# Early-fusion transformer layer on one core: other engine orders, other queues for the first loads

## The chip, the cores and the metric

The kernel runs on one core of one Trainium2 chip. The metric is the device time of one execution in microseconds (us). One execution was also recorded by the profiler; its rows are what the prediction argues from.

## The reference, cut to what matters

Sixteen images of 36 patches, each with a text of 77 rows, go through one layer. E is 256, there are 16 heads, and the feed-forward part has 1024 inner columns.

```python
tok = einsum('bnd,de->bne', patches(x), W) + b              # D = 768
h = layernorm(concat([cls, tok]) + pos) * gamma + beta      # 37 rows an image
h = concat([h, txt], axis=1)                                # 114 rows an image
h = h + attn(layernorm(h))      # latent attention, causal, keys and values from one latent of 128
h = h + ffn(layernorm(h))       # down(silu(gate(x)) * up(x))
# each of gate, up, down: the input is rounded to 8 bits by its row's maximum,
# the weights to -1, 0, 1 by the mean of their absolute values
```

## The kernel before, in words

The work goes by pairs of images, 0 to 7. For a pair `i` and an image `x` of it, each helper issues one step on one engine, and each engine's program is a list of such calls written out by hand, with semaphores between the engines. An engine runs its list strictly in order, so a step that waits holds back all that stands behind it. What changes is the order of these lists (GpSimd from L434, ScalarE from L620, VectorE from L933, TensorE from L1374) and the loads.

Embedding. `embed(t)` (L1155) multiplies twelve blocks of patches by the weights and adds a bias by a product with the identity. Tiles 0 and 1 hold one pair each; tiles 2 to 5 hold three images each (`TRIPLE`, 111 rows): tiles 2 and 3 the first and second images of pairs 2 to 4, tiles 4 and 5 those of pairs 5 to 7. ScalarE gathers a triple tile's patches (`gather_patches`, L522). VectorE takes statistics (`embed_stat`, `embed_aggr`), centres (`embed_centre`) and normalises (`embed_norm`), GpSimd takes the root (`embed_root`). The bias of the triple tiles lies in `rows3`, is loaded by L344 and L345 in pieces of 37 rows and one of ten, and is made ready by `ready_bias3` (L749) on VectorE. The tokens of a triple tile go from `tokn` into `h` by DMAs on SP (`place_tokens`, L320), two an image, and `ln1_stat` (L785) of a later pair waits for them by `ld_tok`.

Attention of a pair: `ln1_stat`, `ln1_aggr`, `ln1_norm` on VectorE with `ln1_root` on GpSimd; `transpose_xn`, `project_q`, `project_lat`, `project_k`, `project_v` on TensorE, each emptied by ScalarE (`evac_xnT`, `evac_q`, `evac_lat`, `evac_k`, `evac_v`). For each image: `scores` (TensorE, L1274), `row_max` in two halves (VectorE, L809), `split_max` (GpSimd), `transpose_max`, `scores_T`, `add_max` (TensorE) with `evac_max` (ScalarE), `exp` in two halves (ScalarE), `values` in two halves (TensorE), `evac_yT`, `transpose_y`, `attn_sum` and `attn_out` (VectorE), `residual` (GpSimd).

Feed-forward of an image: `ln2_stat`, `ln2_aggr`, `centre`, `input_max`, `input_step`, `input_inverse`, `input_round` on VectorE with `ln2_root` and `input_scales` on GpSimd; `transpose_fx` and `evac_fxT`; twice `gate` (TensorE), `tanh` (ScalarE), `gate` (VectorE), `up` (TensorE), `up` (VectorE, the hidden product); `hidden_max` and three small steps, `quant` (ScalarE), `transpose_hid` in two halves, `evac_hT`, `down`, `ffn_out` and `store` on SP.

The weights of the feed-forward part come in three loads of 1 MB. `sum_abs` sums their absolute values (gate and up on ScalarE, L612, down on VectorE, L912), `sum_weights` (TensorE, L1209) adds up over the partitions, `weight_scales` (VectorE) makes the factors, `round_weights` (ScalarE) and `ternary` (VectorE) round each matrix.

The loop `Fori(2, 7)` has five rounds on each engine. A round holds the feed-forward part of pair `i - 2` or `i - 1`, the end of the attention of pair `i - 1` and the attention of pair `i`, all interleaved. Steps before and after it are written out.

Loads. SP issues in this order: embedding weights (768 KB), patches of pair 0 (303 KB each pair), the rows of bias, position, gamma and beta (404 KB), query weights (256 KB), attention weights (640 KB), patches of pair 1, gate and up weights (1 MB each), patches of pairs 2 to 4, the pieces for `rows3` (242 KB), down weights (1 MB), the text of pairs 2 to 7 (924 KB), patches of pairs 5 to 7. ScalarE issues the identity, the text of pair 0, five small loads of constants and the text of pair 1. `ready_earlier` and `ready_copies` (VectorE) wait for all the constants.

PSUM: the banks `G_ps` and `U_ps` serve the feed-forward part and the embedding of tiles 1 to 5, `M0` and `M1` the attention's small products, `S_ps` the scores.

## Time and profile before

| | |
|---|---|
| median of 3 runs | 251.65 us (251.33 to 680.68) |
| the profiled execution | 251.18 us, span 249.3 us |
| busy: TensorE, its weight loads | 217.3 us (87%), 156.0 us |
| busy: VectorE, ScalarE, GpSimd | 175.8, 143.0, 67.7 us |
| mean granted clock of TensorE | 0.95 |

The highest of the three runs stands far off the other two, and no other number rests on it. In the trace PE is TensorE's matmul, PEld its weight load, DVE VectorE, ACT ScalarE, POOL GpSimd; SPq and ACTq are the DMA issues of SyncE (SP) and ScalarE. `<-` names what ended an engine's idle time.

### The profile page before, as it was taken

The page shows a single profiled execution, that of the slowest core. Times are in us where ns is not written, and L with a number is a line of the kernel's source. Part 1 is how long each engine was busy: PE and PEld are TensorE (multiplying, and loading weights), DVE is VectorE, ACT ScalarE, POOL GpSimd, SP SyncE. Part 2 cuts the span into 40 slices and gives each one's busy share as a digit, 9 for nine tenths or more (in the row PEclk, how much of TensorE's full clock was granted, in tenths as well). Part 3 has the DMA queues.
Part 4 walks back from the last instruction along what each step waited for, and adds up shares of the span by engine and source line. Part 5 has one row for each costly group of instructions (what it writes and reads, how often), then busy time and mean ns, then how long its engine had stood idle before and what let it go on. Part 6 is the DMA issues. An engine that isn't in the chain of part 4 may idle for free.

```text
span 249.3 us, 7371 instructions
## 1 busy us (share of the span) xinstructions
PE 217.3 (87%) x2772; PEld 156.0 (63%) x2772; DVE 175.8 (71%) x411; ACT 143.0 (57%) x209; POOL 67.7 (27%) x208
## 2 busy tenths in 40 slices
PE   7678289897789999999999999999999988947773
PEld 2457167775567587668757876776678566524562
DVE  0162037819979878887888798788878897984940
ACT  2035207477447577576758576766667585564341
POOL 5030002305841153033404231531144054213000
PEclk9999859999999999999999999999999999995955
DMA  6996750000000001000000000010000000000101
GB/s 210 310 395 213 205 159 14 20 21 0 4 22 18 3 12 32 0 0 19 19 0 0 26 11 0 0 37 0 0 19 19 0 3 3 21 20 0 39 0 39
DMA packets 8847, 11.92 MB, mean 48 GB/s; under 512 B 1407, under 2 KB 6815, under 8 KB 8829
## 3 DMA queue, kind: packets, MB, share of 16 engines
q1 hardware_dynamic: 8071, 11.27, 14.2%
q10 hardware_dynamic: 758, 0.42, 0.6%
q8 instruction: 11, 0.18, 0.3%
q14 instruction: 7, 0.06, 0.1%
HBM read 9.36 MB, written 1.87 MB: 45 GB/s over the span
## 4 chain that ended last, share of the span: by engine, by line
PE 58%; ACT 10%; SPq 8%; DVE 8%; issue 6%; DMA 6%; POOL 3%; DVEq 0%; POOLq 0%; ACTq 0%
PE GU_ps L1363 6%; PE M L1324 5%; DMA rows<-tok_rows 5%; PE GU_ps L1371 5%; PE S_ps L1289 5%; SPq L344 4%; PE GU_ps L1355 4%; PE GU_ps L1347 4%; PE M L1235 4%; PE S_ps L1298 4%; ACT hT L609 3%; PE GU_ps L1168 3%; ACT hq L604 3%; PE M L1253 3%; DVE nmax L814 3%
## 5 line engine op out<-in xcount | busy, mean ns | idle before, releaser
L814 DVE TENSOR_REDUCE nmax<-S_ps 114x8 f32<-114x912 f32 x32 | 33.9, 1100 | 1.4 <-PE S_ps L1289 1.2
L574 ACT ACTIVATE prob<-S_ps 114x912 f32<-114x912 f32 x32 | 28.9, 928 | 9.3 <-PE S_ps L1314 9.3
L400 POOL TENSOR_TENSOR nmax_p<-nmax,ones 114x16 bf16<-114x16 f32 x16 | 4.2, 264 | 84.0 <-DVE nmax L814 84.0
L599 ACT ACTIVATE th<-GU_ps,xs 114x512 f32<-114x512 f32 x29 | 19.9, 687 | 10.4 <-PE GU_ps L1347 9.4
L881 DVE TENSOR_TENSOR hid<-ga,GU_ps 114x512 f32<-114x512 f32 x29 | 19.7, 681 | 5.1 <-PE GU_ps L1355 4.8
L1168 PE MATMUL GU_ps<-w_emb,pat 128*111 128x256 f32 (+1 forms) x60 | 16.4, 431 | 7.8 <-DVE rows L751 4.5
L875 DVE SCALAR_TENSOR_TENSOR ga<-th,GU_ps 114x512 f32<-114x512 f32 x29 | 19.4, 670 | 3.0 <-ACT th L599 2.8
L1363 PE MATMUL GU_ps<-ident,hq 114*128 114x114 f32 x120 | 16.2, 279 | 4.2 <-ACT hq L604 3.9
L1324 PE MATMUL M<-prob,vone 114*32 114x114 f32 x512 | 18.5, 266 | 1.4 <-ACT prob L574 1.1
L887 DVE TENSOR_REDUCE hs<-hid 114x1 f32<-114x1024 f32 x16 | 19.3, 1208 | 0.3
L604 ACT ACTIVATE hq<-hid,hs 114x1024 f32<-114x1024 f32 x16 | 18.4, 1152 | 1.2 <-DVE hs L901 1.2
L1168 PEld LDWEIGHTS GU_ps<-w_emb,pat 128*111 128x111 f32 (+1 forms) x60 | 11.7, 200 | 11.8 <-issue 6.9
L1355 PE MATMUL GU_ps<-wu,fxT 128*114 128x512 bf16 x58 | 18.0, 392 | 1.0 <-DVE hid L881 0.8
L581 ACT COPY yT<-M 128x456 f32<-128x456 f32 x16 | 8.6, 538 | 17.7 <-PE M L1324 17.6
L1347 PE MATMUL GU_ps<-wg,fxT 128*114 128x512 bf16 x58 | 17.9, 390 | 0.8 <-ACT fxT L592 0.7
L609 ACT ACTIVATE hT<-GU_ps 128x912 bf16<-128x912 f32 x15 | 14.0, 933 | 6.8 <-PE GU_ps L1363 6.8
L1363 PEld LDWEIGHTS GU_ps<-ident,hq 114*128 114x128 f32 x120 | 12.6, 147 | 7.9 <-issue 7.0
L568 ACT COPY maxT<-M 128x456 bf16<-128x456 bf16 x16 | 8.6, 535 | 15.5 <-PE M L1308 15.4
L1324 PEld LDWEIGHTS M<-prob,vone 114*32 114x32 f32 x512 | 11.4, 109 | 9.1 <-issue 8.0
L1298 PE MATMUL S_ps<-qT,kT 32*114 32x114 f32 x512 | 17.1, 269 | 0.0
L1289 PE MATMUL S_ps<-kT,qT 32*114 32x228 f32 x256 | 16.3, 367 | 0.8 <-ACT kT L554 0.8
L1298 PEld LDWEIGHTS S_ps<-qT,kT 32*114 32x114 f32 x512 | 14.2, 174 | 3.5 <-issue 2.7
(163 smaller groups left out, 464.0 us busy)
## 6 DMA issues: line engine op xcount, KB each, us to landing
pat<-patches SPq DMA_DIRECT2D x8, 303.0 KB, 9.8
out<-res SPq DMA_DIRECT2D x16, 112.0 KB
wg_f<-w_gateT SPq DMA_DIRECT2D x1, 1024.0 KB, 11.9
wu_f<-w_upT SPq DMA_DIRECT2D x1, 1024.0 KB, 13.9
wd_f<-w_downT SPq DMA_DIRECT2D x1, 1024.0 KB, 12.6
h<-txt SPq DMA_DIRECT2D x1, 924.0 KB
w_emb<-tok_w SPq DMA_DIRECT2D x1, 768.0 KB, 5.5
attn<-w_attn SPq DMA_DIRECT2D x1, 640.0 KB, 9.0
```

The lines of the kernel that those rows point to most:

```text
L574: act.activation(prob[0:T, 2 * n:2 * n + 2].rearrange("p g c t -> p g (c t)"), S_ps[0:T, 2 * n:2 * n + 2, 0:4 * T], ACT.Exp).then_inc(s_pr ...
L599: act.activation(th[0:T, x, n], bank[0:T], ACT.Tanh, scale=xs[0:T, x, 2:3]).then_inc(s_th, 1)
L604: act.activation(hq[0:T, x], hid[0:T, x], ACT.Copy, scale=hs[0:T, x, 4:5], bias=MAGIC).then_inc(s_hq, 1)
L609: act.activation(hT[:, x].rearrange("p (b k) t -> p b (k t)", b=2), banks[:, :, 0:IK // 2 * T], ACT.Copy, bias=-MAGIC).then_inc(s_hT, 1)
L814: dve.tensor_reduce(nmax[0:T, x, p * 2 * HPB:(p + 1) * 2 * HPB].rearrange("p (j c) -> p j c", j=2), S_ps[0:T, p * 2:p * 2 + 2, 0:HPB * T]. ...
L1168: pe.matmul(EMB_PS[t][0:r], tile[:, k], w_emb[:, k], start=k == 0, stop=False)
L1289: mm = pe.matmul(S_ps[0:T, j, f * 2 * T:(f + 1) * 2 * T], qT[row(j), f, x * T:(x + 1) * T], kT[row(j), :, f, x * T:(x + 1) * T], start=Fal ...
L1298: mm = pe.matmul(S_ps[0:T, j, c * T:(c + 1) * T], kT[row(j), c % 2, c // 2, x * T:(x + 1) * T], qT[row(j), c // 2, x * T:(x + 1) * T], sta ...
L1324: mm = pe.matmul(YT_ps[at:at + COL, hd // HPB], vone[0:T, x, hd], prob[0:T, hd % 8 // 2, hd // 8 * 2 + hd % 2], start=True, stop=True)
L1347: mm = pe.matmul(bank[0:T], fxT[:, x, k], wg[:, k, n * HALF:(n + 1) * HALF], start=k == 0, stop=k == EK - 1)
L1355: mm = pe.matmul(bank[0:T], fxT[:, x, k], wu[:, k, n * HALF:(n + 1) * HALF], start=k == 0, stop=k == EK - 1)
L1363: mm = pe.transpose(banks[:, half, k * T:(k + 1) * T], hq[0:T, x, at * P:(at + 1) * P], ident[0:T, 0:T])
```

## The change

- **Loads.** The embedding weights come in three loads of 256 KB, each with its semaphore, and `embed(0)` waits for each third as it needs it. The patches of pair 0 and the `rows` loads go from SP to the head of ScalarE's queue. The `rows3` loads go from SP to the end of ScalarE's queue, and each piece of 37 rows is cut into 36 and 1. The text of pairs 2 to 7 is cut into 64 and 13 rows.
- **Waits.** `ln1_stat(2, ...)` waits for the token copies of pair 2 alone (4 of 24) and later pairs for the other 20.
- **Banks.** Tiles 2 and 4 of the embedding use `G_ps` instead of `U_ps`.
- **Orders.** The lists of all four engines are in another order, with other waits between TensorE's steps. The loop now begins at `transpose_fx(i - 2, 0)`, which stood at the end of the round before. Each step is issued as often as before, except for warm-up matmuls: 8 instead of 11.

```diff
-        EMB_PS = (M1[:, 0:E], U_ps[:, 0:E], U_ps[:, 0:E], U_ps[:, 0:E], U_ps[:, 0:E], U_ps[:, 0:E])
+        EMB_PS = (M1[:, 0:E], U_ps[:, 0:E], G_ps[:, 0:E], U_ps[:, 0:E], G_ps[:, 0:E], U_ps[:, 0:E])
...
-        N_TOK = 2 * GROUP * 32
+        N_TOK = 2 * 32, (BATCH - 2 * WHOLE - 2) * 32
...
+                    landed = ld_tok[0 if n // 2 == WHOLE else 1]
...
-            sp.dma_start(w_emb[:], tok_w.rearrange("(k p) e -> p k e", p=P)).then_inc(ld_emb, 16)
-            load_patches(0, ld_pat[0])
-            sp.dma_start(rows[0:FULL], tok_rows[0:FULL]).then_inc(ld_row, 16)
-            sp.dma_start(rows[FULL:ROWS], tok_rows[FULL:ROWS]).then_inc(ld_row, 16)
+            for m in range(EMB_PARTS):
+                k = slice(m * PK // EMB_PARTS, (m + 1) * PK // EMB_PARTS)
+                sp.dma_start(w_emb[:, k], tok_w.rearrange("(k p) e -> p k e", p=P)[:, k]).then_inc(ld_emb[m], 16)
...
-            for m in range(GROUP):
-                sp.dma_start(rows3[m * IMG:(m + 1) * IMG], tok_rows[0:IMG, 0:2]).then_inc(ld_row3, 16)
-            sp.dma_start(rows[ROWS:TRIPLE, 2:4], tok_rows[0:TRIPLE - ROWS, 2:4]).then_inc(ld_row3, 16)
             load_ffn(2, wd_f, w_downT, IK)
...
+            act.dma_start(pat[:, 0], patches[0]).then_inc(ld_pat[0], 16)
+            act.dma_start(rows[0:FULL], tok_rows[0:FULL]).then_inc(ld_row, 16)
+            act.dma_start(rows[FULL:ROWS], tok_rows[FULL:ROWS]).then_inc(ld_row, 16)
             act.dma_start(ident[:], identity).then_inc(ld_ident, 16)
...
+            for m in range(GROUP):
+                for a, b in ((0, NPATCH), (NPATCH, IMG)):
+                    act.dma_start(rows3[m * IMG + a:m * IMG + b], tok_rows[a:b, 0:2]).then_inc(ld_row3, 16)
...
             evac_wq(0)
+            evac_wq(1)
             sum_abs(0, wg_f, wg)
-            evac_wq(1)
+            sum_abs(1, wu_f, wu)
             evac_xnT(0)
...
-            ready_halves()
+            ready_earlier()
             ready_bias()
-            ready_earlier()
-            ready_copies()
             embed_stat(0)
...
             ready_bias3()
+            sum_abs(2, wd_f)
+            weight_scales()
             row_max(0, 0, 0)
             row_max(0, 0, 1)
...
```

TensorE's new list from the first projection to the loop, and one round of the loop:

```python
project_q(0); project_lat(0); project_k(0); project_v(0); sum_weights(); scores(0, 0)
embed(2); transpose_max(0, 0); scores_T(0, 0); add_max(0, 0)
embed(3); values(0, 0, 0); values(0, 0, 1); scores(0, 1); transpose_y(0, 0); transpose_xn(1)
embed(4); transpose_max(0, 1); scores_T(0, 1); project_lat(1); add_max(0, 1); project_q(1); project_k(1)
values(0, 1, 0); values(0, 1, 1); scores(1, 0)
embed(5); transpose_max(1, 0); scores_T(1, 0); add_max(1, 0); transpose_y(0, 1); project_v(1); scores(1, 1)
values(1, 0, 0); values(1, 0, 1)
with pe.Fori(2, PAIRS - 1) as i:      # waits left out
    transpose_fx(i - 2, 0); transpose_y(i - 1, 0); transpose_xn(i); gate(i - 2, 0, 0); up(i - 2, 0, 0)
    project_q(i); gate(i - 2, 0, 1); transpose_max(i - 1, 1); scores_T(i - 1, 1); up(i - 2, 0, 1)
    transpose_fx(i - 2, 1); add_max(i - 1, 1); project_lat(i); gate(i - 2, 1, 0); project_k(i)
    up(i - 2, 1, 0); values(i - 1, 1, 0); gate(i - 2, 1, 1); up(i - 2, 1, 1); scores(i, 0)
    values(i - 1, 1, 1); transpose_hid(i - 2, 0, 0); transpose_hid(i - 2, 0, 1); project_v(i)
    transpose_y(i - 1, 1); transpose_max(i, 0); scores_T(i, 0); add_max(i, 0); down(i - 2, 0)
    transpose_hid(i - 2, 1, 0); values(i, 0, 0); transpose_hid(i - 2, 1, 1); values(i, 0, 1)
    scores(i, 1); down(i - 2, 1)
```

VectorE's round now begins with `attn_out(i - 1, 0)`, `row_max(i - 1, 1, 1)`, `gate(i - 2, 0, 0)`, `up(i - 2, 0, 0)`, the input steps of `(i - 2, 1)`, and ends with `ln1_norm(i + 1, ...)`, `row_max(i, 1, 0)`, `ffn_out(i - 2, 1)`, `attn_sum(i, 0)`. ScalarE rounds the three weight matrices after `evac_k(0)`, after `exp(0, 0, 1)` and after `gather_patches(4)`. After the loop `attn_sum(7, 1)`, `input_round(7, 0)` and `attn_out(7, 1)` stand ahead of or among the steps of `hidden_max(6, 1)` on VectorE, `transpose_fx(7, 0)` and the first gates of pair 7 ahead of `transpose_hid(6, 1, ...)` on TensorE, and `quant(6, 1)` and `evac_hT(6, 1)` behind `tanh(7, 0, 0)` and `tanh(7, 0, 1)` on ScalarE.

## Rows read from the trace of the kernel before

**Rows 1.** Windows: start:end us, PE PEld DVE ACT POOL busy, PEclk, DMA, GB/s.

```profile
0.00:20.00 20.00, 15.23 (x59) 9.01 (x60) 6.60 (x20) 5.17 (x7) 5.97 (x26) 1.00 0.91 306
...
0.00:31.82 31.82, 21.12 (x114) 13.67 (x115) 7.77 (x23) 9.60 (x15) 5.97 (x26) 0.97 0.80 262
31.82:37.50 5.68, 5.68 (x18) 4.19 (x18) 1.89 (x3) 0.00 (x0) 0.53 (x2) 0.57 0.54 172
37.50:70.51 33.01, 29.36 (x456) 22.65 (x453) 23.25 (x54) 20.91 (x26) 12.97 (x24) 1.00 0.05 12
70.51:94.10 23.59, 22.24 (x330) 15.91 (x328) 20.67 (x48) 15.77 (x25) 6.94 (x22) 1.00 0.06 16
94.10:186.58 92.48, 90.06 (x1328) 65.42 (x1328) 77.67 (x185) 63.34 (x96) 27.69 (x88) 1.00 0.04 10
186.58:249.30 62.72, 48.89 (x532) 34.17 (x532) 44.54 (x103) 33.33 (x48) 13.65 (x46) 0.86 0.05 14
```

**Rows 2.** Timeline of SP's DMA issues: start us, us, queue, line, what.

```profile
4.79 0.50 SPq L317 DMA_DIRECT2D wu_f<-w_upT  x1
...
6.80 11.09 SPq L344 DMA_DIRECT2D rows<-tok_rows  x3
17.93 3.07 SPq L345 DMA_DIRECT2D rows<-tok_rows  x1
21.04 0.40 SPq L317 DMA_DIRECT2D wd_f<-w_downT  x1
```

**Rows 3.** Waits, whole span: us in total, times, longest.

```profile
DVE rows L751 <- DMA rows<-tok_rows: 10.6, 1, 10.6
...
DVE a_st L794 <- DMA h<-tokn: 6.1, 1, 6.1
ACT wqT L505 <- PE GU_ps L1182: 6.0, 1, 6.0
```

**Rows 4.** Timeline before the loop: start us, us, instruction, idle before.

```profile
3.49 0.36 ACTq L499 DMA_DIRECT2D ident_h<-consts  x1
...
11.65 0.18 DVE L731 TENSOR_SCALAR first_h<-first_h 32x114 bf16<-32x114 bf16 x1 [1.58 <-DMA ident_h<-consts]
...
18.87 0.53 ACT L532 COPY xnT<-M 128x456 f32<-128x456 f32 x1
...
26.33 1.04 PE L1289 MATMUL S_ps<-kT,qT 32*114 32x228 f32 x16 [0.84 <-ACT kT L554]
...
31.59 2.12 DVE L814 TENSOR_REDUCE nmax<-S_ps 114x8 f32<-114x912 f32 x2
...
37.30 0.36 PE L1308 MATMUL M<-ident_h,nmax_p 114*128 114x114 bf16 x4
...
59.73 2.84 PE L1168 MATMUL GU_ps<-w_emb,pat 128*111 128x256 f32 x12 [1.59 <-DVE embn L770]
...
70.51 0.36 PE L1338 MATMUL GU_ps<-ident,fq 114*128 114x114 f32 x2
```

**Rows 5.** Groups of instructions by line: busy us, mean ns, idle before.

```profile
L914 DVE TENSOR_REDUCE w_abs<-wd_f 128x1 f32<-128x2048 f32 x1 | 2.3, 2276 | 0.0
...
L614 ACT ACTIVATE wu<-wu_f 128x2048 bf16<-128x2048 f32 x1 | 1.9, 1917 | 0.0
```

**Rows 6.** DMA issues by tile: KB each, us from issue to landing.

```profile
wu_f<-w_upT SPq DMA_DIRECT2D x1, 1024.0 KB, 13.9
```

**Rows 7.** Waits of TensorE's weight loads in one round, 96.11 to 119.25.

```profile
PEld S_ps L1314 <- ACT maxT L568: 0.7, 1, 0.7
```

**Rows 8.** Timeline after the loop: start us, us, instruction, idle before.

```profile
221.00 1.22 DVE L887 TENSOR_REDUCE hs<-hid 114x1 f32<-114x1024 f32 x1
...
223.11 0.42 DVE L826 TENSOR_TENSOR y<-M,rsum 114x256 f32<-114x256 f32 x1
...
226.88 0.64 PE L1338 MATMUL GU_ps<-ident,fq 114*128 114x114 f32 x2 [1.02 <-ACT hT L609]
...
230.63 0.58 PE L1338 MATMUL GU_ps<-ident,fq 114*128 114x114 f32 x2
```

More of the change, by code:

```diff
@@ L190, in fusion_kernel @@
         ld_const = sem("ld_const")
-        ld_emb = sem("ld_emb")
+        ld_emb = [sem(f"ld_emb_{n}") for n in range(EMB_PARTS)]
         ld_row = sem("ld_row")
@@ L1151, in warm_up @@
                 pe.wait_ge(set_warm, 1)
-                for _ in range(11):
+                for _ in range(8):
                     pe.matmul(S_ps[:, 0], warm[:, 0:P], warm[:], start=True, stop=True)
@@ L1477, in _ @@
-                pe.wait_ge(s_v, i + 1)
-                transpose_max(i, 0)
                 pe.wait_ge(s_hid, i * 4 - 5)
                 up(i - 2, 1, 1)
-                add_max(i, 0)
+                scores(i, 0)
+                values(i - 1, 1, 1)
                 pe.wait_ge(s_ga, i * 4 - 4)
@@ L1485, in _ @@
                 transpose_hid(i - 2, 0, 1)
+                pe.wait_ge(s_yT, i * 2)
+                project_v(i)
                 pe.wait_ge(s_k, i * 2 + 2)
                 transpose_y(i - 1, 1)
-                values(i, 0, 0)
-                scores(i, 1)
+                pe.wait_ge(s_v, i + 1)
+                transpose_max(i, 0)
+                scores_T(i, 0)
+                add_max(i, 0)
                 pe.wait_ge(s_hT, i * 2 - 3)
                 down(i - 2, 0)
-                values(i, 0, 1)
@@ L1518, in _ @@
-                pe.wait_ge(s_ga, i * 4 - 2)
-                transpose_fx(i - 1, 1)
-                pe.wait_ge(s_q, i + 2)
-                project_k(i + 1)
-                values(i, 1, 0)
+            pe.wait_ge(s_hT, 10)
+            transpose_fx(5, 0)
+            pe.wait_ge(s_yT, 13)
+            transpose_xn(7)
+            pe.wait_ge(s_y, 12)
+            transpose_y(6, 0)
+            pe.wait_ge(s_fxT, 11)
+            gate(5, 0, 0)
+            pe.wait_ge(s_xnT, 8)
+            project_lat(7)
@@ L1523, in _ @@
+            pe.wait_ge(s_y, 13)
+            project_q(7)
+            pe.wait_ge(s_lat, 8)
+            transpose_max(6, 1)
+            pe.wait_ge(s_ga, 21)
+            gate(5, 0, 1)
+            scores_T(6, 1)
+            add_max(6, 1)
+            pe.wait_ge(s_res, 10)
+            up(5, 0, 0)
+            pe.wait_ge(s_q, 8)
+            project_k(7)
+            pe.wait_ge(s_ga, 22)
+            transpose_fx(5, 1)
+            pe.wait_ge(s_hid, 21)
+            up(5, 0, 1)
             pe.wait_ge(s_fxT, 12)
@@ L1524, in _ @@
             gate(5, 1, 0)
+            values(6, 1, 0)
             scores(7, 0)
             values(6, 1, 1)
+            pe.wait_ge(s_hid, 22)
+            up(5, 1, 0)
             pe.wait_ge(s_ga, 23)
@@ L1543, in _ @@
             scores(7, 1)
+            pe.wait_ge(s_hT, 11)
+            down(5, 0)
             pe.wait_ge(s_v, 8)
@@ L1551, in _ @@
             transpose_y(7, 0)
+            transpose_max(7, 1)
             pe.wait_ge(s_hT, 12)
             transpose_fx(6, 0)
-            transpose_max(7, 1)
+            down(5, 1)
             pe.wait_ge(s_fxT, 13)
```

493 lines of the change are left out of this document (232 added, 261 removed).

## The prediction

> **What bounds the kernel now.** I read the busy time by stages first, then the waits, the queue of SyncE (SP), the timeline of the start, and the end. The stages are cut at places that the changed kernel has too. In the rounds of the loop (70.51 to 186.58, five of them) TensorE is busy 22.2 of 23.6 us in the first and 90.06 of 92.48 us in the other four at full clock, so it idles only 0.6 us a round [rows 1]: the loop is bound by TensorE, with VectorE second (77.67 of 92.48). The slack lies at both ends. Up to 31.82 TensorE works 21.12 us; from 31.82 to 37.5 its granted clock is 0.57; from 37.5 to 70.51 it idles 3.65 us; after the loop it idles 13.8 of 62.72 us with the clock at 0.86 [rows 1].
>
> Why the start is slow is seen on SP's queue. The three 37-row loads of the bias rows of the triple tiles take 11.09 us to issue, the ten-row one after them 3.07 us, and the down weights are issued only at 21.04 [rows 2]. VectorE has the add on those rows (L751) at the head of its queue and sits 10.6 us behind it [rows 3]; the row maxima of the first image, whose scores end at 27.37, run at 31.59 [rows 4]. TensorE's next embedding waits for the same add. Later VectorE stands 6.1 us at the third pair's statistics, which wait until the tokens of two tiles with six images each way have landed [rows 3].
>
> **The profiled execution** took 251.18 us, 1.9 us more than its span of 249.3; the median of the runs shown is 251.65. The sum is made against 251.2.
>
> **The change, part by part.**
>
> *Loads and the way to the first scores.* The bias rows move to ScalarE's queue, the down weights follow the patches of three pairs at once. The first row of the stages gives 306 GB/s, so 6.12 MB had moved by 20.0 [rows 1]. The bytes up to the end of the down weights are 7.5 MB in the new order (sizes from the load list of the code); the missing 1.4 MB at the same or a slightly better rate take 4 to 5 us: they land at 24 to 25. The sum over them on VectorE is 2.28 us [rows 5], then the small matmul that adds these sums up, taken at 0.4: 24.8 + 2.3 + 0.5 = 27.6. That matmul now stands ahead of the first scores on TensorE, so the scores start at 27.6.
>
> The other chain to the scores: ScalarE now sums both gate and up weights before it empties the transposed input. The up weights landed at 4.79 + 13.9 = 18.7 [rows 2, 6]; with 0.25 MB more ahead I take 19.3. The sum takes 1.92 [rows 5] and 0.2 for reading its result, so the input is emptied from 21.4 on, where it was at 18.87: 2.5 us late. From there to the first scores' own products it took 7.5 us before (18.87 to 26.33) [rows 4]; the fold of the key and value weights, 1.6 us of it, now runs ahead: 5.9, so 27.3. Both chains meet within 0.3 us. Row maxima follow 1.4 us after the start of the scores: 29.0 against 31.59, a gain of 2.6.
>
> A third chain begins with a VectorE instruction that is now the first in its queue and waits for the constants. Before, they were there at 11.65, 8.2 us after the last of their loads was issued at 3.49 [rows 4]. Three loads now stand ahead of them on ScalarE's queue, at some 0.5 us each as on SP [rows 2]: 5.0 + 8.2 = 13.2. Before, it was 7.2 us from 11.65 to the evacuation of the transposed input at 18.87 [rows 4]; the bias add, done by then, now comes after the constants with its two matmuls, 1.0 more: 13.2 + 8.2 = 21.4. So the third chain is level with the second, and it decides from 13.2 us on. Bounds: 9 (the queues share evenly) and 18 (the queue falls back as far as the loads behind it on SP).
>
> The Trainium skill, "DMA: Bandwidth & Descriptors", section "Issuing engines are not separate DMA queues", says that loads issued from several engines run on the same 16 DMA engines and interleave, so that a second queue saves issue time only. By that rule the split of the first loads over two queues brings no byte earlier, and the constants stand behind 0.7 MB more; the trace fits it so far as the DMA engines are 0.80 busy on average up to 31.82. My sum takes nothing for the early stretch; by a belief in two independent queues it would be up to 3 us lower.
>
> *Edits priced at nothing.* Three warm-up matmuls fewer and embedding weights in three loads: TensorE waits for data there anyway, and the start of the first embedding sets none of the chains; without that cover an embedding's own 2.8 us [rows 4] bounds it on either side. Seven more issues on ScalarE, 0.36 us each as the one at 3.49 [rows 4], 2.5 in all, lie in the 6.0 us that it waits for the first fold [rows 3]; if they were held as SP's were, they would push the folds back, which is the second rival's price. The text in two loads of 64 and 13 rows: nothing waits for it. The same instructions run on the engines in every stage, so no busy time is added.
>
> *From the first scores to the loop.* The next embedding took 31.82 to 37.5, most of it at the lower clock of 1.2 GHz; at 2.4 GHz the twelve matmuls of its twin take 2.84 us (59.73) [rows 4], 3.3 with the bias: 2.3 us less, as no idle stretch as long as the one before 31.82 is left. So the transposed maxima come at 29.0 + 3.2 = 32.2 instead of 37.30, 5.1 earlier. From there to the transpose at 70.51 it took 33.2 us [rows 4]. Of the 3.65 us that TensorE idles in that stage [rows 1] I take 3 as gone: the third pair now waits for its own four token copies only, and two embeddings alternate between two banks, so one need not wait for the centring of the last. Between 0 and 4.5 are possible; new waits stand in the way of more, among them the rounding of the weights that ScalarE now does between its evacuations. The loop begins at 62.5 instead of 70.51: **-8.0**, bounds -1 (constants at 18) and -11.
>
> *The loop.* The work is the same; only waits can go. I walked one round of the new orders by hand with the durations of this trace. Five waits come out on TensorE: the second input transpose behind a gate on VectorE (0.2), the keys behind the latent's evacuation (0.3), the last up product behind the third hidden product (0.4), the transposed maxima behind the split on GpSimd (0.45), the values behind an exponential (0.4): 1.7 us. The fourth, as an example: the scores start 11.0 us into the round, their maxima can start 1.4 later, find VectorE at the fourth hidden product until 12.6 and take 2.1 (as at 31.59) [rows 4]; the split takes 0.7, so 15.4, where TensorE is free at 14.95. The old round has 1.2 us of such waits, the largest the 0.7 us of the weight load behind the transposed maxima [rows 7], and some 1.2 us of gaps at its waits. Errors of such a walk are of the size of the difference, and in it the VectorE queue runs with hardly a pause. I take -0.2 a round: **-1.0**, with -5.5 (waits and part of the gaps gone) and +7 (1.4 a round) as ends.
>
> *After the loop.* The last image's attention output, at 223.11, comes behind the hidden maximum of the sixth pair (1.2 us) and its scale [rows 8]; it now runs ahead of them. The last pair's first transpose no longer waits for the evacuation that ends at 226.8: it sat 1.02 us behind it at 226.88 [rows 8], and can now go some 4 us sooner. But the second image's transpose (230.63) still waits for that evacuation, which now comes after two tanh, and from there the end is one chain of gates, maxima, rounding and products at the lower clock. I take half: **-2.0**, ends -4 and +2.
>
> Sum: 251.2 - 8.0 - 1.0 - 2.0 = **240.2 us**.
>
> **Rivals.**
> 1. *The constants come late.* VectorE's first instruction holds everything behind it. With them at 18 the scores start 4.5 us later, TensorE idles from 17.5 on, and its clock falls as it did after the idle stretch before 31.82 (2.3 us): -8 becomes about -1, 247.2 us. For: 8.2 us for loads of a few kB. Against: less than 0.4 MB stood on that queue and it still landed before the attention weights.
> 2. *The loads do not get faster.* If SP or ScalarE is held at its issues again, the down weights land at 30 and the sum of the weights, now ahead of the scores, holds TensorE to 33: 5.4 us lost, 245.6. For: SP was held 14 us [rows 2]. Against: it was held at the 37- and 10-row loads, and the 128-row ones before took 0.5 each.
> 3. *The loop becomes VectorE's: slower.* The second half of a row maximum (1.1 us) and three small steps now stand ahead of the first gates, and the last up product stands ahead of the next scores on TensorE, so a late VectorE holds the attention too. With 2.5 us more a round: 251.2 - 8 + 12.5 - 2 = 253.7. It decides for slower than before from 2.0 us a round on, a period over 25.2. For: VectorE is 84% busy there. Against: it waits for TensorE in the rounds of before.
> 4. *The loop comes near TensorE's own work.* 1.1 us off each round and 3 off the end: 251.2 - 9 - 5.5 - 3 = 233.7.
>
> **How the numbers follow.** Forecast 0.66; rivals in order 0.08, 0.09, 0.07, 0.10. The range 233.5 to 247.5 holds the forecast's own bounds and rivals 1, 2 and 4. A measurement of this kernel tells about 2% from no change, 246.2 and 256.2 on this execution. Below 246.2 lie the forecast, rival 4, most of rival 2 and some of rival 1: 0.84. Slower by over 2% needs rival 3 at its worst: 0.05. The rest, 0.11.
>
> **What would show it.** Right: down weights issued before 15 and no issue on SP over a few us; row maxima of the first image at 28 to 30; clock 1.0 through the second embedding; the first input transpose of the feed-forward part at 61 to 64; a loop period of 22.7 to 23.2. Wrong: VectorE's first instruction after 14; a period over 23.5; the last chain no shorter than 62 us after the loop.

## The result and the profile after

The changed kernel takes 240.44 us, the median of four runs (239.83 to 241.28). Its time over that of the kernel before, undisturbed runs only (all four of this kernel, two of the kernel before), is 0.956, 95% interval 0.951 to 0.962: faster by 4.4%. The forecast was 240.2. The sum was nearly right, its terms were not. The profiled execution took 241.28 us with a span of 239.7. Cut at the same three places, in us, the terms are

| | before | after | gain | forecast |
|---|---|---|---|---|
| up to the loop | 70.51 | 65.88 | 4.6 | 8.0 |
| five rounds | 116.07 | 115.93 | 0.1 | 1.0 |
| after the loop | 62.72 | 57.89 | 4.8 | 2.0 |

The busy time by stages, after (start:end; length, then PE, PEld, DVE, ACT and POOL busy, PEclk, DMA share, GB/s), answers to [rows 1]:

```profile
0.00:33.31 33.31, 23.91 (x117) 15.67 (x117) 10.64 (x31) 11.44 (x17) 6.00 (x26) 0.95 0.98 274
33.31:36.43 3.12, 3.12 (x19) 2.43 (x16) 2.12 (x2) 2.54 (x3) 0.54 (x2) 1.00 0.20 76
36.43:65.88 29.45, 27.99 (x447) 21.67 (x446) 20.68 (x46) 15.92 (x21) 11.64 (x21) 1.00 0.05 11
65.88:89.37 23.49, 22.63 (x336) 16.62 (x333) 20.13 (x49) 16.19 (x25) 7.94 (x24) 1.00 0.06 16
89.37:181.81 92.44, 90.17 (x1330) 66.34 (x1329) 79.49 (x185) 63.01 (x96) 27.97 (x90) 1.00 0.03 10
181.81:239.70 57.89, 45.89 (x534) 31.82 (x532) 44.07 (x101) 33.23 (x48) 13.51 (x46) 0.93 0.05 16
```

The rounds are what they were: 0.57 us of idle TensorE a round against 0.6. The stage from the transposed maxima (36.43; 37.30 before) to the loop is 3.8 us shorter, the last stage 4.8 at a clock of 0.93 instead of 0.86. What comes ahead of the third embedding got longer, 33.31 against 31.82.

SP's queue after (start, us, queue, line, what), to hold against [rows 2]:

```profile
4.70 0.47 SPq L319 DMA_DIRECT2D wu_f<-w_upT  x1
5.21 1.44 SPq L316 DMA_DIRECT2D pat<-patches  x3
6.69 1.69 SPq L319 DMA_DIRECT2D wd_f<-w_downT  x1
8.43 13.92 SPq L346 DMA_DIRECT2D h<-txt  x2
```

The down weights are issued at 6.69 instead of 21.04, early as forecast. The long stop of SP has not gone: it stands now at the text (13.92 us), which nothing waits for soon. And the down weights still arrive late. VectorE's timeline, answering to [rows 3, 4]:

```profile
14.71 0.18 DVE L737 TENSOR_SCALAR first_h<-first_h 32x114 bf16<-32x114 bf16 x1 [14.71 <-DMA ident_h<-consts]
...
29.27 2.29 DVE L920 TENSOR_REDUCE w_abs<-wd_f 128x1 f32<-128x2048 f32 x1 [4.51 <-DMA wd_f<-w_downT]
...
33.45 2.12 DVE L820 TENSOR_REDUCE nmax<-S_ps 114x8 f32<-114x912 f32 x2 [0.76 <-PE S_ps L1295]
```

The constants were there at 14.71 (forecast 13.2), the down weights at 29.27 (24 to 25), and VectorE stood 4.51 us for them. TensorE, behind:

```profile
23.45 3.01 PE L1241 MATMUL M<-xnT,w_q 128*128 128x228 f32 x8
...
31.70 0.36 PE L1217 MATMUL GU_ps<-w_abs,ones 128*128 128x3 f32 x2 [1.62 <-DVE w_abs L920]
31.99 0.35 PE L1287 MATMUL S_ps<-const_h 32*114 32x328 bf16 x4
...
33.31 2.84 PE L1174 MATMUL GU_ps<-w_emb,pat 128*111 128x256 f32 x12
...
36.43 0.36 PE L1314 MATMUL M<-ident_h,nmax_p 114*128 114x114 bf16 x4
...
65.88 0.41 PE L1344 MATMUL GU_ps<-ident,fq 114*128 114x114 f32 x2
```

The first scores start at 31.99, 2.72 us after the landing: the sum over the weights, the small product, then the scores. The query product took 3.01 us, most of it at half clock (1.78 at full clock, in a run below). The third embedding took its 2.84.

### The profile page after: what moved, and what is told of

It is laid out like the page before. It is cut to its first block, busy times and chain, and to the rows that moved or that the text cites. A ratio compares the mean times of both kernels' runs of the same rounds, so it can differ in the third digit from the quotient of the medians.

```text
span 239.7 us, 7365 instructions
## 1 busy us (share of the span) xinstructions
PE 213.7 (89%) x2769; PEld 154.6 (64%) x2769; DVE 177.1 (74%) x411; ACT 142.3 (59%) x209; POOL 67.6 (28%) x208
## 4 chain that ended last, share of the span: by engine, by line
PE 66%; DMA 9%; DVE 8%; issue 6%; ACT 5%; SPq 2%; POOL 2%; POOLq 0%; DVEq 0%; ACTq 0%
DMA wd_f<-w_downT 9%; PE S_ps L1304 7%; PE S_ps L1295 6%; PE GU_ps L1377 6%; PE GU_ps L1353 5%; PE M L1330 5%; PE M L1241 5%; PE GU_ps L1361 5%; PE GU_ps L1369 3%; PE GU_ps L1174 3%; DVE nmax L820 3%; PE M L1232 3%; PE S_ps L1277 3%; PE M L1250 3%; PE S_ps L1287 2%
## 5 line engine op out<-in xcount | busy, mean ns | idle before, releaser
L820 DVE TENSOR_REDUCE nmax<-S_ps 114x8 f32<-114x912 f32 x32 | 34.5, 1099 | 5.8 <-PE S_ps L1295 5.7
L881 DVE SCALAR_TENSOR_TENSOR ga<-th,GU_ps 114x512 f32<-114x512 f32 x29 | 19.8, 682 | 5.4 <-ACT th L605 5.3
L405 POOL TENSOR_TENSOR h<-h,y 114x256 f32 (+1 forms) x16 | 11.8, 740 | 26.5 <-DVE y L832 26.5
L1377 PE MATMUL GU_ps<-wd,hT 128*114 128x256 bf16 x112 | 15.7, 286 | 0.0
L1241 PE MATMUL M<-xnT,w_q 128*128 128x228 f32 x64 | 15.5, 390 | 0.2
## 6 DMA issues: line engine op xcount, KB each, us to landing
wd_f<-w_downT SPq DMA_DIRECT2D x1, 1024.0 KB, 22.6
```

The costliest lines, as they stand in the source:

```text
L820: dve.tensor_reduce(nmax[0:T, x, p * 2 * HPB:(p + 1) * 2 * HPB].rearrange("p (j c) -> p j c", j=2), S_ps[0:T, p * 2:p * 2 + 2, 0:HPB * T]. ...
L881: dve.scalar_tensor_tensor(ga[0:T, x, n], th[0:T, x, n], 1.0, bank[0:T], ALU.add, ALU.mult).then_inc(s_ga, 1)
L1241: mm = pe.matmul(M1[:, f * 2 * T:(f + 1) * 2 * T], w_q[:, k, f * P:(f + 1) * P], xnT[:, k], start=k == 0, stop=k == EK - 1)
L1377: mm = pe.matmul(bank[0:T, 0:E], hT[:, x, k], wd[:, k], start=k == 0, stop=k == IK - 1)
```

## The experiments

The theory to test: the start is set by the down weights' landing, since their sum now stands ahead of the first scores; the loop stands at TensorE's own work; what follows the loop gained by order, and by TensorE's clock. Rivals: the constants at the head of VectorE's queue set the start; VectorE sets the loop; order alone sets the end. The table has one profiled execution of each kernel: when the sum over the down weights starts (that is, they are in and VectorE is free), when the first scores start, when the loop is entered, and how long the part after the loop is, in us. The last column is the median of all runs of that kernel. The kernel before, run beside them, took 249.0 to 251.4 us (medians of the five sets), so medians of different sets are compared by their ratios to it. The five rounds took 115.8 to 116.1 in each, but for the one that leaves work out on TensorE (113.8) and its companion (115.7).

| kernel | down-weight sum | first scores | loop entered | after the loop | median us |
|---|---|---|---|---|---|
| before | 39.95 | 24.93 | 70.51 | 62.72 | 251.65 |
| changed | 29.27 | 31.99 | 65.88 | 57.89 | 240.44 |
| loads alone | 36.65 | 28.52 | 67.24 | 60.28 | 247.30 |
| constants later | 27.94 | 30.66 | 64.55 | 56.17 | 239.53 |
| text later | 25.44 | 28.16 | 62.08 | 56.16 | 236.86 |
| both | 25.77 | 29.71 | 63.67 | 56.17 | 238.35 |
| half the down product | 28.74 | 31.45 | 66.99 | 56.91 | 239.29, one run |
| half the hidden maximum | 28.39 | 31.11 | 66.65 | 55.67 | 239.55, one run |
| before, filled after the loop | 40.94 | 26.41 | 71.64 | 58.39 | 246.38 |
| changed, old end | 28.26 | 31.18 | 68.07 | 60.05 | 244.75 |
| scales behind the scores | 28.34 | 24.67 | 65.43 | 57.96 | 240.21 |
| one embedding load | 28.12 | 30.84 | 64.73 | 57.70 | 239.84 |
| shared wait | 28.86 | 31.58 | 68.90 | 57.22 | 243.01 |
| filled start | 28.57 | 31.59 | 65.48 | 56.52 | 240.54 |
| third embedding in the gap | 28.12 | 24.45 | 63.76 | 58.27 | 239.96 |
| the same, filled end | 28.44 | 24.76 | 64.92 | 56.31 | 238.15 |
| text later, again | 25.50 | 29.43 | 63.39 | 58.23 | 237.14 |
| gather first | 28.28 | 24.61 | 60.10 | 58.19 | 235.69 |
| gather first, filled end | 28.23 | 24.56 | 60.04 | 56.30 | 233.78 |

**Loads alone.** The old orders, PSUM banks and waits with the new loads.

```diff
-            sp.dma_start(w_emb[:], tok_w.rearrange("(k p) e -> p k e", p=P)).then_inc(ld_emb, 16)
-            load_patches(0, ld_pat[0])
+            for m in range(EMB_PARTS):
...
```

> The old orders, banks and waits with the new loads alone. Loads theory: the start is early because the patches, rows and constants land early, not because of the order; then the first embedding starts near 5.1 us, the constants are in at 14 to 15 us as in the changed kernel (before 18.9), and the loop is entered 3.5 to 5 us before 70.51, at 65.5 to 67; the loop (116.1) and what follows it (62.7) stay as they were, so the time is 246.5 to 248 against 251.2 before. Order theory: the gain of the start needs the new order, so the loop is entered at 69 to 70.5 and the time is 250 to 251.

247.30 (245.18 to 248.99), ratio 0.987 (0.980 to 0.994): in the profiled execution, the fastest, the loads alone bring the loop 3.3 us forward, a little under the loads theory's 3.5 to 5. But not in the way that the theory says. The constants came at 14.15, later than before (11.65 [rows 4]; the 18.9 above is wrong), and so did the first scores (28.52 against 24.93). What gained is the third embedding: it no longer waits for the add on the bias rows, starts 0.9 us earlier and runs at full clock (2.84 us against 5.21).

```profile
30.89 2.84 PE L1174 MATMUL GU_ps<-w_emb,pat 128*111 128x256 f32 x12
...
34.01 0.36 PE L1314 MATMUL M<-ident_h,nmax_p 114*128 114x114 bf16 x4
```

The transposed maxima follow at 34.01, ahead of the changed kernel's 36.43. So in these two executions the new order of the start, with the weight sums ahead of the first scores, loses 2.4 us; from the maxima to the loop the new orders and waits gain 3.8. After the loop it took 60.28 in old order, already 2.4 less than before with nothing changed there: the clock was 0.93 in that part instead of 0.86.

**Constants later, text later, both.**

```diff
-            ready_earlier()
             ready_bias()
...
             embed_centre(1)
+            ready_earlier()
             ready_copies()
```

> The changed kernel with VectorE's three operations on the constants moved from the head of its queue to behind the centring of the second embedding. Constants theory (the wait for the constants until 14.71 us sets the first scores): the first embedding's statistics run some 3 us earlier, the first scores start near 29 instead of 31.99, and the time is 2 to 3 us below the changed kernel's 240.4. Down-weight theory (VectorE's sum over the down weights, which wait for their landing at 29.27, stands ahead of the first scores): what is early on VectorE waits there, the first scores stay at 31.5 to 32.5, and the time is within 0.7 us of the changed kernel's.

```diff
             load_ffn(2, wd_f, w_downT, IK)
+            sp.wait_ge(ld_ffn[2], N_FFN)
             for a, b in ((0, TEXT_FULL), (TEXT_FULL, TXT)):
```

> The changed kernel with the rest of the text issued only after the down weights have landed. Contention theory: the down weights land at 23.5 to 25.5 instead of 29.27, since the text no longer shares their transfer; the first scores then wait for the key transform that is ready at 30.5, start at 30.3 to 31, and the time falls by 1 to 1.6 us. Rival, in which the down weights are late through their own queue and not through the text: they land at 28.5 to 29.5, and the first scores and the time stay.

> Both edits together: the constants' operations behind the second embedding's centring, and the text after the down weights. If the two waits stand one behind the other (each hides the other's gain), the first scores start at 27.5 to 29 instead of 31.99, and the time falls by 3 to 4.4 us, more than the sum of the two alone. If only one of them decides, the time is that of the better one of the two alone, within 0.6 us.

With the constants out of the way the scores came 1.3 us earlier than in the changed kernel; but the down weights had landed 1.3 earlier too, and 27.94 + 2.72 is 30.66: they followed the weights, not the constants. With the text held back the weights were summed at 25.44, the scores started at 28.16, again 2.72 later, and the time is 236.86, ratio 0.945 (0.939 to 0.950). That confirms contention with what stands behind the weights, at more than twice the forecast size: I had the keys ready only at 30.5, but in this execution the clock did not fall and they were ready earlier. From issue to landing (last number, us) the down weights took, in the changed kernel and with the text held:

```profile
wd_f<-w_downT SPq DMA_DIRECT2D x1, 1024.0 KB, 22.6
```

```profile
wd_f<-w_downT SPq DMA_DIRECT2D x1, 1024.0 KB, 19.0
```

It is no scatter: 21.5 to 22.6 us in all nine executions in which the text follows at once, 18.9 to 19.2 in all eight in which it waits. But the semaphore stands ahead of the patches of pairs 5 to 7 too, which SP issues behind the text (at 22.39 in the changed kernel, 26.93 here). How the 3.6 us divide between text and patches was not tried. The two-microsecond windows of the run with the text held, columns as above:

```profile
20.00:22.00 2.00, 0.67 (x5) 0.27 (x4) 1.57 (x6) 1.85 (x2) 1.67 (x4) 1.00 1.05 353
...
24.00:26.00 2.00, 1.67 (x9) 1.30 (x7) 1.03 (x3) 1.05 (x4) 0.00 (x0) 1.00 0.21 72
...
28.00:30.00 2.00, 2.00 (x41) 1.64 (x41) 0.92 (x6) 1.59 (x2) 0.00 (x0) 1.00 1.08 329
30.00:32.00 2.00, 2.00 (x11) 1.61 (x10) 1.76 (x2) 2.00 (x3) 0.16 (x1) 1.00 1.17 116
32.00:34.00 2.00, 2.00 (x56) 1.67 (x57) 1.04 (x4) 0.57 (x2) 0.74 (x4) 1.00 0.97 217
```

and those of the changed kernel:

```profile
20.00:22.00 2.00, 0.77 (x4) 0.34 (x2) 1.56 (x9) 1.12 (x1) 1.55 (x4) 1.00 1.06 351
...
24.00:26.00 2.00, 2.00 (x7) 1.78 (x6) 0.74 (x4) 0.55 (x2) 0.00 (x0) 0.50 1.17 240
26.00:28.00 2.00, 1.69 (x6) 1.20 (x4) 0.00 (x0) 0.82 (x3) 0.00 (x0) 0.69 1.06 193
28.00:30.00 2.00, 1.78 (x8) 1.39 (x8) 0.73 (x1) 1.40 (x4) 0.00 (x0) 1.00 1.09 195
```

Two things are to be seen. Text and last patches together are a slow transfer: where they follow the weights, 28 to 34 in the first fence, the DMA engines are counted busy throughout and move 221 GB/s on average (329, 116 and 217), against 353 at 20; in the second fence the down weights share such a stretch, 209 on average (240, 193, 195). And TensorE idled much alike at 20 to 22 in both, but the clock fell to 1.2 GHz in one execution and not in the other.

Both edits together missed: 238.35, no better than the text alone. TensorE was then through with its transposes and folds at 19.8 and idled to 23.08, because ScalarE summed the up weights before it emptied them; the clock fell to 0.50, the query product took 3.38, and the keys were late.

**What bounds the loop.** Half the down product, then half the hidden maximum.

```diff
-                for k in range(IK):
+                for k in range(IK // 2):
```

> The changed kernel; the down product multiplies only four of its eight blocks, so half of that product is left out and TensorE has 0.44 us less work for each half of a pair, 0.88 a round. Theory that the loop now stands at TensorE's own work: the period of a round falls from 23.1 to 22.1 to 22.4. Rival, VectorE or a chain over several engines sets the period: it stays at 23.0 to 23.1.

```diff
-                dve.tensor_reduce(hs[0:T, x, 0:1], hid[0:T, x], AX_X, ALU.max, apply_absolute_value=True).then_inc(s_hmax, 1)
+                dve.tensor_reduce(hs[0:T, x, 0:1], hid[0:T, x, 0:HALF], AX_X, ALU.max, apply_absolute_value=True).then_inc(s_hmax, 1)
```

> The changed kernel; the maximum over the hidden values reads only half of the columns, so half of that reduction is left out and VectorE has 0.6 us less for each half of a pair, 1.2 a round. TensorE theory: the period stays at 23.0 to 23.1. VectorE theory: it falls to 21.9 to 22.4. A chain over several engines: both this run and the one with half of the down product fall by 0.2 to 0.6 each.

A round starts with the first input transpose. With half the down product the starts are

```profile
90.04 0.36 PE L1344 MATMUL GU_ps<-ident,fq 114*128 114x114 f32 x2
...
112.73 0.36 PE L1344 MATMUL GU_ps<-ident,fq 114*128 114x114 f32 x2
```

22.69 apart, against 23.1, so the forecast of 22.1 to 22.4 was missed. TensorE's busy time fell by 0.65 us a round (0.88 was expected), and 0.41 came off. With half the hidden maximum the rounds are 23.03 to 23.12 apart: of 1.1 us less busy time on VectorE at most 0.1. So VectorE's work does not set the round, and TensorE's does, but only for the next 0.4 us; what holds the rest back was not tried.

**Why the end is shorter.** The kernel before with matmuls of no use where TensorE idles after the loop, and the changed kernel with the old order there.

```diff
+            pe.wait_ge(s_prob, 32)
+            fill(6, 1)
...
+            fill(3, 1)
...
+            pe.wait_ge(s_hid, 30)
+            fill(6, 3)
...
```

> The kernel before, with 23 more matmuls of no use in the places where TensorE idles after the loop (9 around the transposes of the seventh pair's hidden values, 14 in the last chain); nothing else differs. Clock theory (some 3 of the 4.8 us that the change gained after the loop are TensorE's clock, which fell in the old tail because the engine idled there): the granted clock stays at 1.00 to the end, the last up and down products take their full-clock durations, and the time is 2 to 3.5 us below before's 251.4. Order theory (the 4.8 us are the new order's): the time is that of before or up to 1 us more.

```diff
-            down(6, 0)
-            transpose_hid(6, 1, 0)
-            pe.wait_ge(s_res, 13)
-            transpose_hid(6, 1, 1)
...
+            down(6, 0)
...
```

> The changed kernel with the last part (from the seventh pair's second up product on) in the old order on TensorE, ScalarE and VectorE. Order theory as forecast: what follows the loop gets 1.5 to 2.5 us longer, and the time is 242 to 243. If the order is also what keeps the clock up, the last products fall to half clock again and the time is 244.5 to 246. Null: the order at the end is worth nothing, and the time stays at 239.5 to 241.

With the fillings the clock is 1.00 to the end, the last part takes 58.39 instead of 62.72 though TensorE has more to do, and the time is 246.38, ratio 0.984 (0.975 to 0.993): the clock theory holds there. Four-microsecond windows of the kernel before, and of the filled one (its view has TensorE alone: busy, clock, DMA):

```profile
220.00:224.00 4.00, 1.86 (x14) 1.20 (x12) 3.33 (x10) 2.48 (x4) 0.58 (x2) 1.00 0.00 0
224.00:228.00 4.00, 2.26 (x10) 1.58 (x10) 2.30 (x8) 1.38 (x3) 2.58 (x10) 0.55 0.00 0
...
240.00:244.00 4.00, 3.45 (x16) 3.12 (x16) 0.48 (x1) 1.41 (x2) 0.00 (x0) 0.50 0.10 29
```

```profile
220.00:224.00 4.00, 3.07 (x19) 1.00 0.11 31
224.00:228.00 4.00, 2.52 (x16) 1.00 0.00 0
...
240.00:244.00 4.00, 3.03 (x22) 1.00 0.12 33
```

Before, TensorE was busy 1.86 of 4 us and in the next window the clock was 0.55. In the old order the last part is 62.72, 60.28 and 60.05 where the clock fell, 58.39 where it did not; in the new order 56.5 to 58.3 where it fell, 56.16 or 56.17 in the three executions where it held to the last products. So the order itself is worth 58.39 - 56.17 = 2.2 us, near the 2.0 forecast; the other 2.6 of the 4.8 are the clock's: it cost 4.3 before (62.72 - 58.39) and costs 1.7 after (57.89 - 56.17).

That the new order is what spares these 2.6 is not shown. With the old end the changed kernel took 244.75, in the range for an order that also keeps the clock up; but its profiled execution got there by entering the loop 2.2 us later, at 68.07, a scatter of the start. Its last part is 60.05, only 2.2 longer than the changed kernel's 57.89, as order alone has it, and the clock in it is the same. The last part with the loads alone, then with the old end (columns as in the stages above, where the changed kernel's clock is 0.93 too):

```profile
183.32:243.60 60.28, 46.16 (x532) 31.53 (x532) 44.63 (x103) 33.36 (x48) 13.66 (x46) 0.93 0.05 15
```

```profile
183.85:243.90 60.05, 45.95 (x534) 31.61 (x532) 44.72 (x101) 33.39 (x48) 13.67 (x46) 0.93 0.05 15
```

Reckoned against 58.39 and 56.17, the clock cost 4.3, 1.9 and 1.7 us in three executions of the old order and 0 to 2.1 in the eleven of the new one that do all the work and have no fillings there. The medians lean towards the new order: fillings took 3.9 us off the old one (250.25 to 246.38 in one set) and 1.8 and 1.9 off the new one in the two pairs below.

**One embedding load, shared wait, filled start.**

```diff
-EMB_PARTS = 3
+EMB_PARTS = 1
```

> The changed kernel with the embedding weights in one load instead of three. Since the constants at 14.71 and the down weights at 29.3 decide the start, the first embedding may start later (7 to 9 us instead of 5.05) without any effect: time 239.5 to 241. If the first embedding's chain were critical, the time would be 1 to 3 us longer.

```diff
-        N_TOK = 2 * 32, (BATCH - 2 * WHOLE - 2) * 32
+        N_TOK = 2 * GROUP * 32, 2 * GROUP * 32
...
-                    landed = ld_tok[0 if n // 2 == WHOLE else 1]
+                    landed = ld_tok[(t - WHOLE) // 2]
```

> The changed kernel with the third pair waiting again for all three images of its tiles, as before, instead of its own. VectorE's wait for the third pair's tokens grows from 0.8 us by the 2.5 us that four more issues of 0.53 to 0.75 take; that is ahead of the loop, where TensorE has work without a gap: if that work covers it, the loop's entry and the time stay (within 0.5 us); if not, the entry is 1 to 2.5 us later.

```diff
             fold_kv()
+            fill(6)
             transpose_xn(0)
...
+            fill(8)
             sum_weights()
```

> The changed kernel with 14 matmuls of no use on TensorE where it waits at the start: 6 ahead of the first transposes and 8 ahead of the weight sums. Clock theory (of the runs of this start those whose clock falls while TensorE waits for the down weights pay 1 to 2 us in the third embedding): the granted clock stays at 1.00 from 20 to 38 us, the third embedding takes 2.84, the loop is entered 36.5 us after the down weights land, at 64.5 to 66, and the time is 0.5 to 1.5 us below the changed kernel's 240.4. Rival: the clock falls all the same, or the fillers only delay what waits behind them: 240.4 to 242.

The three embedding loads bring nothing that shows (239.84 with one). The third pair's own wait brings a good part of the stretch to the loop: without it VectorE stands 5.5 us at its statistics instead of 0.8. The wait of the changed kernel (us, times, longest), and the instruction in this run's timeline:

```profile
DVE a_st L800 <- DMA h<-tokn: 0.8, 1, 0.8
```

```profile
53.55 0.43 DVE L800 BATCH_NORM_STATS2 a_st<-h 114x6 f32<-114x256 f32 x1 [5.53 <-DMA h<-tokn]
```

TensorE then waits 2.74 us for row maxima until 61.66 and goes on at half clock; from the first scores to the loop it is 37.32 us instead of 33.89, 3.4 longer, more than expected, and the time is 243.01, ratio 0.974 (0.964 to 0.985). The filled start did as the clock theory says in the profile (clock 1.00 from 20 on, third embedding 2.84, loop at 65.48), but its four runs spread from 239.85 to 243.44 and their median, 240.54, shows no gain: inconclusive as to time.

**Nothing of the weight scales ahead of the first scores,** on top of the constants and the text later; then one further wait removed at a time.

```diff
             sum_abs(0, wg_f, wg)
-            sum_abs(1, wu_f, wu)
             evac_xnT(0)
...
             evac_k(0)
+            sum_abs(1, wu_f, wu)
...
-            sum_abs(2, wd_f)
-            weight_scales()
             row_max(0, 0, 0)
             row_max(0, 0, 1)
+            sum_abs(2, wd_f)
+            weight_scales()
...
-            sum_weights()
             scores(0, 0)
...
             add_max(0, 0)
+            sum_weights()
```

> The text after the down weights and the constants' operations behind the second embedding's centring, and besides nothing of the weight scales ahead of the first scores: ScalarE turns the first pair's normalised rows, queries and keys before it sums the up weights, VectorE takes the first row maxima before it sums the down weights, TensorE runs the first scores, their transposed maxima and the max-add before the weight sums and the third embedding. Theory (the first scores stand behind work that doesn't need them and behind a clock that falls while TensorE waits): the query product starts near 20 at full clock, the first scores near 25 (28.16 with the text alone moved), and the loop is entered at 59.5 to 61 (62.08), so the time is 234 to 236. Rival: TensorE's own work from there to the loop is what is left, and the third embedding, now later by the scales, gives it back: entry at 61.5 to 63, 236.5 to 238.

The first scores came at 24.67, as forecast, and the gain was lost all the same (loop entered at 65.43, 240.21 us): TensorE had nothing until the row maxima were split, and the clock fell (busy, clock, DMA).

```profile
26.00:28.00 2.00, 0.24 (x8) 1.00 0.18 16
28.00:30.00 2.00, 0.74 (x12) 0.89 1.00 344
30.00:32.00 2.00, 2.00 (x52) 0.50 1.22 137
32.00:34.00 2.00, 1.75 (x8) 0.50 0.99 189
34.00:36.00 2.00, 2.00 (x6) 0.50 0.66 249
```

Neither theory had that. Three more kernels follow. In the first the third embedding goes into the gap, and the weights are summed in another bank; the second adds fillings after the loop; the third repeats the held-back text.

```diff
-        WSUM_PS = G_ps[:, 0:3]
+        WSUM_PS = U_ps[:, 0:3]
...
             evac_k(0)
-            sum_abs(1, wu_f, wu)
             gather_patches(2)
+            sum_abs(1, wu_f, wu)
...
             scores(0, 0)
+            embed(2)
...
             scores_T(0, 0)
+            pe.wait_ge(dkvT_sb, 1)
+            sum_weights()
             add_max(0, 0)
-            sum_weights()
             pe.wait_ge(wscale, 1)
-            embed(2)
-            pe.wait_ge(dkvT_sb, 1)
```

> The run with nothing of the weight scales ahead of the first scores, with the third embedding moved into the stretch in which TensorE waited for the first row maxima (its bank is freed by summing the weights in another one). Idle-and-clock theory: the first scores at 24.7 as there, the third embedding at full clock right behind them, the transposed maxima at 29.3 as there and the rest at full clock, so the loop is entered at 58.5 to 60.5 (62.08 in the best run so far, 65.43 without the filling), and the time is 233 to 235.5. Rival, a chain over VectorE and GpSimd (row maxima, down-weight sum, weight scales) is what is late: the loop is entered at 62 or later and the time is 236 or more.

> The same, with 19 matmuls of no use where TensorE waits after the loop. Clock theory: what follows the loop is 56.0 to 56.4 us in every run instead of 56.2 to 57.9, so the time is 0 to 1.5 us below the kernel without them, with less scatter. Rival: they delay what waits behind them, and the time is 0.5 us or more above it.

> The changed kernel with the rest of the text issued after the down weights, once more, beside the two above on the same chip: 236 to 238 as in its first run (236.86), the loop entered at 61.5 to 63.5. If its gain had been luck of that run (the down weights land 1 us apart between runs of one kernel), it comes out at 238.5 to 240.

The gap was filled and the transposed maxima came at 29.07 at full clock, but the next embedding then waited 3.08 us, to all appearance for its gathered patches, which ScalarE made ready behind the rounding of the gate weights (done at 34.26, the embedding starts at 34.36), and took 4.50 us, most of it at the lower clock: loop entered at 63.76, 239.96 us, a miss. The fillings took 2.0 us off the end as expected (56.31), and 1.8 off the median. The text later came out at 237.14, so its gain was no luck; in this execution the clock did fall, at 24 to 26 and after the loop.

In the last two kernels ScalarE's gather and the first exponentials go ahead of that rounding; the second has the fillings too.

```diff
             evac_v(0)
+            gather_patches(3)
             evac_max(0, 0)
-            round_weights(0, wg_f)
-            gather_patches(3)
             exp(0, 0, 0)
             exp(0, 0, 1)
+            round_weights(0, wg_f)
...
+            embed_norm(2)
             ternary(0, wg_f, wg)
-            embed_norm(2)
```

> The run with the third embedding in the gap, with ScalarE's gather for the fourth embedding and the first exponentials ahead of the rounding of the gate weights, and VectorE's third normalisation ahead of their ternary step. Idle-and-clock theory: the fourth embedding starts at 31 to 31.5 instead of 34.36 and takes 2.8 at full clock instead of 4.5, the first values follow at 34.5 (39.23), the loop is entered at 58.8 to 60.5 and the time is 233 to 235.5. Rival: the ternary weights, now later, or another wait ahead of the loop takes it back: entry at 61.5 or later and 235.5 or more.

> The same with the 19 matmuls of no use after the loop. Clock theory: what follows the loop is 56.2 to 56.5 (56.26 in its first run, 58.2 without the fillers where the clock fell), and the time is 0.5 to 2 us below the kernel without them. Rival: no difference, or longer by the fillers.

```profile
26.07 2.84 PE L1175 MATMUL GU_ps<-w_emb,pat 128*111 128x256 f32 x12
...
31.32 2.84 PE L1175 MATMUL GU_ps<-w_emb,pat 128*111 128x256 f32 x12
...
60.04 0.41 PE L1345 MATMUL GU_ps<-ident,fq 114*128 114x114 f32 x2
```

That was the place: both embeddings at full clock, the loop entered at 60.04. Which of the moves does it was not tried apart. With the fillings the page's clock row is 9 in all 40 slices, and the time is 233.78 us, ratio 0.943 (0.937 to 0.948); without them 235.69, 0.947 (0.940 to 0.954). The start was as expected, the unfilled time 0.2 above its range, though by its loop entry the theory held. The filled version is faster than the kernel before and, by these ratios, than the changed one (0.951 to 0.962).

## Why the prediction was right, and where it was wrong

- *The start, -8.0: the failed step is the landing of the down weights.* "They land at 24 to 25" went by bytes over one rate, and "nothing waits for it" priced the text at nothing. They came at 29.27, since the loads issued behind them, the text and the last patches, ran beside them, and the rate fell from some 350 to some 209 GB/s. With those held back they came at 25.4. All else of this term held: from landing to scores 2.72 (2.8 in the forecast), to the transposed maxima 4.4 (4.6), to the loop 29.45 (30.3). 4.4 late, 1.0 made good: 4.6 instead of 8.0. The landing costs so much only because the new order puts the weight sums ahead of the first scores: with the loads alone the transposed maxima came at 34.01.
- *The rule weighed there*, the Trainium skill's "DMA: Bandwidth & Descriptors", section "Issuing engines are not separate DMA queues": loads of several engines interleave on the same 16 DMA engines. The trace agrees: the constants, with three more loads ahead of them on the second queue, came at 14.71 instead of 11.65. The runs go further than I used it: even on SP's one queue, loads issued later delayed an earlier one, by 3.6 us (22.6 from issue to landing, 19.0 with them held).
- *The other chains.* The constants came 1.5 us later than forecast and decided nothing: they were hidden behind the weights. Rival 1 (constants late, at 18) did not happen, though the prediction's own sign of being wrong, VectorE's first instruction after 14, did.
- *Rival 2* came in its effect, the weights at 29.3 (30 there) holding TensorE, but not by its cause: SP issued them early, at 6.69, and it was their transfer that was slow. Its price of 5.4 us was near the 4.4 found; the time was not 245.6 because the end gave 2.8 more than forecast. SP was held again, 13.92 us, but at the text. The reason given against this rival, that SP was held at the 37- and 10-row loads, leaves out that the moment counts too: the same two text loads took 1.45 us to issue once the weights were in, and the last three patch loads, in the kernel before, 7.76 us at 24.98 where three like them took 1.42 at 5.33. SP's issue of the text in the run that held it (start, us):

```profile
25.44 1.45 SPq L347 DMA_DIRECT2D h<-txt  x2
```

- *The other edits priced at nothing.* The embedding loads cost nothing that shows; ScalarE's seven issues were not held (2.33 us in all). The three warm-up matmuls fewer were not tried alone.
- *The third embedding at full clock* was right in the profiled execution. In three others of the same start it took 4.10 to 4.69, after TensorE had idled for the down weights: with that the loop's entry scatters from 65.88 to 68.07, and the profiled execution is the earliest of these four.
- *The stretch to the loop, -3,* came out at -3.8, and the shared wait shows that the third pair's own wait carries most of it (3.4).
- *The loop, -1.0,* was 0.1. The hand walk set 1.7 us of new waits against 2.4 of old waits and gaps, a difference it could not resolve, as the text said. Rival 3 (VectorE's loop) fell, and rival 4's 1.1 us a round did not come.
- *After the loop, -2.0: the order's part was right, 2.2.* The failed step is taking the lower clock as given ("one chain ... at the lower clock"). The clock cost 4.3 us in the one execution and 1.7 in the other, 2.6 less; how much of that is the order's doing stays open.
- The total was close by luck: start and loop fell 4.3 short and the end gave 2.8 more, most of it the clock's; about 1.4 us is what remains in the span. Of the signs of being right, the early issue and the period of the rounds (23.1) came; short issues on SP (13.92), the row maxima at 28 to 30 (33.45) and the loop's entry at 61 to 64 (65.88) did not.

## What to carry to other kernels

When you forecast a load's landing, count what is issued right behind it: loads that nobody waits for soon are best held by a semaphore until the load that matters is in. Put no reduction over a late load ahead of work that doesn't need it, but give the engine something real to do in the place that becomes free, or the clock takes the gain back. Price every idle stretch of TensorE twice: the wait, and the products after it, which may run at half clock. Where no real work fitted after the loop, matmuls of no use took 2 to 4 us off the last part here; at the start they showed no gain.

## What the runs showed of the hardware that was not expected

- The granted clock after like idling is not the same from one execution of a kernel to the next: with the text held back, TensorE was busy 0.67 of 2 us at 20 to 22 in both executions; in one the query product then ran at full clock (1.78 us), in the other at 0.50 to 0.91 (2.61 us).
- The clock fell after short pauses too, and not each time: in the changed kernel's last part the longest single wait ahead of the fall was 1.02 us; TensorE was busy 2.92 of the 4 us up to 216 and 2.44 of the next 4, in which the clock was 0.80. In the three executions where the last part took 56.16 or 56.17, the same wait of 1.02 us left the clock at 1.00.
- How long an issue holds its engine did not depend on the load's shape alone: the text's two loads (64 and 13 rows) held SP for 13.6 to 14.1 us wherever they were issued right behind the down weights, and for 1.45 or 1.46 us once these had landed. The bias rows, six loads of 36 and one rows on ScalarE's queue, were issued in 2.04 us; as three loads of 37 rows on SP they had taken 11.09 [rows 2]. That it is what the queue still has to move that holds the issue fits all of these, but no run varied it alone.
